# Two attentions on bf16 parts packed by transfers, rewritten as fp32 products over 32-row groups with P transposed on TensorE

**Profiler page.** The page is one execution under the profiler, slowest core; times in us unless marked ns, Lnnn a source line. Parts: engine busy times, 40 slices in busy tenths (PEclk is TensorE's granted clock), DMA queues, the critical chain, the costliest instruction groups (busy, mean ns, idle before and its releaser), DMA issues.

```text
span 81.0 us, 1471 instructions; the slowest of 8 cores (73.8 to 81.0 us)
## 1 busy us (share of the span) xinstructions
PE 68.1 (84%) x511; PEld 50.1 (62%) x511; DVE 37.0 (46%) x103; ACT 33.2 (41%) x82; POOL 17.7 (22%) x34
## 2 busy tenths in 40 slices
PE   4957963939999608999999999999999999999560
PEld 1322943827988306355677999888777666857330
DVE  4544019902006996353751633178698622316220
ACT  1503110730632502064954563442488986302500
POOL 7195002250079790067000200000000000000000
PEclk9999999999999995558999999999999999999999
DMA  0879965179999999600199993000000000000002
GB/s 16 243 116 278 251 192 146 46 149 117 122 268 400 400 304 267 188 0 0 42 152 115 115 118 39 0 0 4 0 8 0 0 0 8 0 0 0 0 0 57
DMA packets 4696, 8.42 MB, mean 104 GB/s; under 512 B 725, under 2 KB 2853, under 8 KB 4434
## 3 DMA queue, kind: packets, MB, share of 16 engines
q1 hardware_dynamic: 4322, 8.05, 44.1%
q0 software_dynamic: 96, 0.26, 2.7%
q10 hardware_dynamic: 272, 0.03, 0.3%
HBM read 6.29 MB, written 0.11 MB: 79 GB/s over the span
## 4 chain that ended last, share of the span: by engine, by line
PE 64%; DMA 15%; DVE 9%; SPq 5%; issue 2%; ACT 1%; DVEq 0%
DMA wv_sb<-wv 15%; PE ringA L664 11%; PE ringV L664 7%; PE pvb L776 6%; SPq L277 5%; PE ringA L880 5%; DVE mxd_sa L593 4%; PE ringV L826 4%; PE ringA L759 4%; PE ringA L736 3%; PE ringA L815 3%; PE ringV L713 3%; PE ringA L863 2%; PE ringV L927 2%; PE ringV L783 2%
## 5 line engine op out<-in xcount | busy, mean ns | idle before, releaser
L585 DVE TENSOR_REDUCE mx_x<-ringV 112x1 f32<-112x375 f32 x16 | 8.0, 543 | 3.5 <-PE ringV L826 3.2
L446 ACT ACTIVATE pT<-ringA 125x448 f32<-125x448 f32 (+1 forms) x16 | 8.0, 544 | 0.5 <-PE ringA L749 0.3
L664 PE MATMUL ringA<-yT_sb,wkT_sb 128*128 128x188 f32 (+1 forms) x16 | 5.5, 528 | 2.1 <-DMA wkT_sb<-wkT 2.1
L688 PE MATMUL pvb<-warm 128*128 128x512 bf16 x12 | 5.4, 590 | 1.2 <-DVE warm L519 1.2
L664 PEld LDWEIGHTS ringA<-yT_sb,wkT_sb 128*128 128x128 f32 x16 | 4.8, 333 | 2.3 <-DMA yT_sb<-yT 2.3
L330 POOL TENSOR_TENSOR rstd<-veps,half 112x1 f32<-112x1 f32 (+1 forms) x3 | 2.0, 669 | 15.8 <-DVE veps L497 15.8
L581 DVE TENSOR_REDUCE mx_sa<-ringV 112x4 f32<-112x448 f32 x4 | 2.5, 620 | 5.3 <-PE ringV L728 5.3
L664 PE MATMUL ringV<-xsT,wkv_sb 128*128 128x375 f32 x8 | 4.7, 724 | 0.0
L664 PE MATMUL ringA<-x3T,w_sb 128*128 128x112 f32 x32 | 4.6, 276 | 0.0
L826 PE MATMUL ringV<-k_pack,q_pack 96*112 96x375 bf16 x16 | 4.5, 330 | 0.1
L736 PE MATMUL ringA<-identb,mxd_sa 112*8 112x112 bf16 x16 | 2.0, 269 | 3.0 <-DVE mxd_sa L595 3.0
(11 more groups left out here) (161 smaller groups left out, 136.0 us busy)
## 6 DMA issues: line engine op xcount, KB each, us to landing
w_sb<-w SPq DMA_DIRECT2D x2, 1024.0 KB, 11.4
k_pack<-k_part SPq DMA_DIRECT2D x6, 187.5 KB, 6.8
wqk_sb<-wqk SPq DMA_DIRECT2D x1, 512.0 KB, 6.3
wkv_sb<-wkv SPq DMA_DIRECT2D x1, 512.0 KB, 11.2
qk_pack<-qk_part SPq DMA_DIRECT2D x4, 128.0 KB, 5.9
wproj_sb<-wproj SPq DMA_DIRECT2D x2, 256.0 KB, 10.6
wq_sb<-wq SPq DMA_DIRECT2D x2, 256.0 KB, 7.6
y_in<-y SPq DMA_DIRECT2D x1, 375.0 KB
```

The costliest lines, as they stand in the source:

```text
L446: act.activation(pT[0:n, slot[0] % PT, :], t[0:n, 0:G * T], ACT.Exp, scale=SCALE).then_inc(a_emptied, 1)
L585: dve.tensor_reduce(mx[a][:, h:h + 1], tile(s)[0:T, 0:J], AX.X, ALU.max).then_inc(v_emptied, 1)
L664: last = mm(t, wt[:, c, c0:c0 + P], rhs[:, c, :], start=(c == 0), stop=(c == CC - 1))
L688: mm(pvb[:, 0, :], warm[:, 0:P], warm[:, :], start=True, stop=True)
```

**Old kernel.**

- time, median of 2 runs: 84.32 us (83.81 to 84.83)
- the profiled execution: 83.07 us
- its span on the slowest core: 81.0 us (cores 73.8 to 81.0)
- TensorE busy, products / weight loads: 68.1 / 50.1 us
- VectorE / ScalarE / GpSimd busy: 37.0 / 33.2 / 17.7 us
- moved by DMA: 8.42 MB, of it 6.29 MB read from HBM
- TensorE busy in 20 to 30 us, 30 to 35 us: 7.69 of 10, 4.28 of 5 us
- TensorE busy in 45 to 52, 52 to 60, 60 to 65, 65 to 70 us: 7.00 of 7, 7.91 of 8, 5.00 of 5, 4.89 of 5 us
- granted clock in 30 to 35, 35 to 40 us; elsewhere: 0.53, 0.79; 1.00
- q2 ends, layer 1's residual product ends, by the chain: 49.4, 71.3 us

**Reference program.**

```python
# layer 0
scale = C ** (-0.5)
x = _layernorm(tgt, ln1_g, ln1_b)
q, k, v = (_heads(t) for t in jnp.split(x @ sa_wqkv, 3, axis=-1))
wei = jnp.einsum('bhtd,bhsd->bhts', q, k) * scale
wei = jnp.where(causal[None, None], wei, NEG_INF)
wei = jnp.where(tgt_padding_mask[:, None, None, :], NEG_INF, wei)
wei = jax.nn.softmax(wei, axis=-1)
sa_out = _merge(jnp.einsum('bhts,bhsd->bhtd', wei, v)) @ sa_wproj + sa_bproj
result = tgt + sa_out
xq = _layernorm(result, ln2_g, ln2_b)
xs = _layernorm(src, ln2_g, ln2_b)
k2, v2 = (_heads(t) for t in jnp.split(xs @ ed_wkv, 2, axis=-1))
q2 = _heads(xq @ ed_wq)
wei2 = jax.nn.softmax(jnp.einsum('bhtd,bhjd->bhtj', q2, k2) * scale, axis=-1)
result = result + _merge(jnp.einsum('bhtj,bhjd->bhtd', wei2, v2)) @ ed_wproj + ed_bproj
h = jax.nn.relu(_layernorm(tgt, ln3_g, ln3_b) @ ff_w1 + ff_b1)
result = result + (h @ ff_w2 + ff_b2)
# layer 1, x = result of layer 0, y = src
q = x @ Wq.T + bq;  k = y @ Wk.T + bk;  v = y @ Wv.T + bv
scores = jnp.where(mask == 0, -1e9, q @ k.T)
return jax.nn.softmax(scores, axis=-1) @ v + x
```

**Change tried.**

- q, k, q2 and k2 stay fp32. Scores are fp32 products over a group of 32 rows, which hold two heads; q is written twice, with the rows of one of the two heads set to zero by a factor `par`, which also holds the scale. Four groups of rows go to four banks.
- The mask is written into the four banks by ScalarE ahead of the self-attention's scores, which are added to it.
- Scores are computed once. VectorE takes the negated maximum, ScalarE takes the exponential with it as bias (in two of the self-attention's groups VectorE subtracts it first, and one exponential takes all four heads), and TensorE transposes P in fp32; the transposed tile is copied to SBUF.
- Layer 1 projects q from the residual behind layer 0, in place of z and of the bias product; the mask is applied by a predicated copy.
- Eight named banks take the place of the rings, and each engine has an order of its own. Who empties a tile is given tile by tile. The packing transfers go; wqk is loaded as wq and wk, y in two transfers, wv ahead of wkv2.
- The last FFN product gives [rows, channels]; the sum with the residual is transposed.

```diff
-STEPS = [s.strip() for s in """
-    x_stats, warm 8, x_hat, x_T, warm 2, identb, y_stats, q, y_bias, k, sel, hide, w, y_hat, k1 0 1, k1 1 0, v,
...
+PE_ORDER = """
+    warm x_T.1 x_T.0 q.0 k.0 q.1 k.1 sa_s.0 v sa_s.1 y_T.0 sa_s.2 y_T.1 sa_s.3 k2.1.0 v2.0 k2.0.0 sa_t.1
+    k2.0.1 sa_t.0 up.0 k2.1.1 sa_t.2 sa_t.3 sa_v.0 sa_v.1 sa_v.2 up.1 sa_n.0 sa_n.1 sa_v.3 sa_n.2 up.5 sa_n.3
+    sa_aT.0 dn.0 sa_aT.1 proj.0 up.6 proj.1 up.2 up.7 v2.2 up.3 up.4 v2.1 r_T.0 r_T.1 dn.1 q2.0 q2.1 dn.2
+    k1.0.0 x_s.1 dn.3 k1.1.0 x_t.1.3 k1.1.1 k1.0.1 x_s.0 x_t.1.1 x_t.1.2 res_T v1.0 x_t.0.0 x_t.0.1 x_s.2
+    x_t.0.3 x_t.1.0 v1.1 x_t.0.2 v1.2 x_t.2.1 x_t.2.2 x_s.3 x_t.2.0 x_t.2.3 x_v.1 x_v.0 x_t.3.3 x_t.3.1 x_n.0
+    x_n.1 x_t.3.0 x_t.3.2 x_v.2 x_v.3 x_n.2 x_aT.0 x_n.3 proj2.0 x_aT.1 proj2.1 q1.0 q1.1 r2 s1.0 s1.1 pT out""".split()
...
+BANKS = [t.split() for t in (
+    "sa_s.0 sa_n.1 sa_aT.1 q2.1 x_s.1.0 x_s.0.0 x_s.2.0 x_s.3.0 q1.0",
...
+            load("x", x_in[:, :], x)
+            load_weight("wq", wq)
+            load_weight("wk", wk)
+            load("y", y_rows[0:HEAVY, :], y_d[0:HEAVY, :])
+            load("y", y_rows[HEAVY:JC, :], y_d[HEAVY:JC, :])
...
+                if kind == "sa_m":
+                    act.copy(psum[0:T, where[t], 0:G * T].rearrange("p (r t) -> p r t", r=G),
+                             hide[:, :].unsqueeze(1).to_broadcast([T, G, T])).then_inc(sa_masked[n], 1)
...
+                    dve.tensor_scalar(z[:, n, 0, :], src[:, 0:T], par[:, 0:1], None, ALU.mult)
+                    dve.tensor_scalar(z[:, n, 1, :], src[:, 0:T], par[:, 1:2], None, ALU.mult)\
+                       .then_inc(emptied[where[t]], 1)
...
+                        last = mm(psum[0:T, b, T * n:T * n + T], qz[rows(p), c, e, :], kT[rows(p), c, :],
+                                  start=False, stop=(s == SA_LAST), skip_group_check=True)
...
+                dve.tensor_tensor(sa_d[:, n, :, :], take(t)[0:T, 0:G * T].rearrange("p (r t) -> p r t", r=G),
+                                  sa_neg[:, n, :].unsqueeze(2).to_broadcast([T, G, T]), ALU.add)\
+                   .then_inc(emptied[where[t]], 1)
...
-                    for p in range(3):
-                        for l in range(2):
-                            last = mm(by_l[:, l, :, :], sel[:, p, 2 * g + l, :, :].rearrange("p r d -> p (r d)"),
-                                      q2_part[:, p, :, :], start=(p == l == 0), stop=(p == 2 and l == 1))
...
-                    mm(t[0:T, 0:J], qpack["x"][0:KD, h, c, 0:T], k2pack[0:KD, key2(g, i):key2(g, i) + J],
-                       start=True, stop=True).then_inc(v_filled, 1)
...
+                if kind == "x_s":
+                    for p in range(G):
+                        t = opened(f"{s}.{p}")
+                        mm(t[0:T, 0:J], q2z[rows(p), c, e, :], k2T[rows(p), c, :], start=True, stop=True)\
+                            .then_inc(filled[where[f"{s}.{p}"]], 1)
+                if kind == "x_t":
+                    for j in range(NJ):
+                        last = tr(t[0:JC, T * j:T * j + T], x_p[:, n, p, JC * j:JC * j + JC], identf[0:T, 0:T])
+                    last.then_inc(filled[where[s]], 1)
+                if kind == "x_v":
+                    for j in range(NJ):
+                        for p in range(G):
+                            last = mm(t[rows(p), 0:T], v2aug[:, j, head(n, p), :], x_pT[:, n, p, j, :],
+                                      start=(j == 0), stop=(j == NJ - 1))
...
+                    act.activation(x_p[:, n, p, :], psum[0:T, where[t], 0:J], ACT.Exp, bias=x_neg[:, n, p:p + 1])\
+                       .then_inc(emptied[where[t]], 1)
...
-                    project(t[:, 0:hi - lo], wq1, P * g, k1T[:, :, lo:hi]).then_inc(a_filled, 1)
...
+                if kind == "q1":
+                    after("proj2")
+                    once.wait_ge(loaded["wqT"], 16)
+                    t = opened(s)
+                    project(t[:, 0:T], wqT, P * n, x2T).then_inc(filled[where[s]], 1)
...
+                    last = mm(t[0:T, 0:J], q1T[:, n, :], k1T[:, n, :], start=(n == 0), stop=(n == CC - 1))
...
+                    dve.copy_predicated(s1[:, :], mk_in[:, :], t[0:T, 0:J]).then_inc(emptied[where["s1"]], 1)
```

More of the change, by code:

```diff
@@ new lines, with bank_table @@
+POOL_ORDER = """
+    x_rs y_rs xb r_rs""".split()
+BANKS = [t.split() for t in (
[10 rows of a table added]
+)]
+FILLS = {"sa_s": 2}
+SA_LAST = [s for s in PE_ORDER if s.startswith("sa_s.")][-1]
+PROJ_FIRST = [s for s in PE_ORDER if s.startswith("proj.")][0]
+PROJ2_FIRST = [s for s in PE_ORDER if s.startswith("proj2.")][0]
+def bank_table():
+    where, fills, cleared = {}, {}, {}
+    for b, tiles in enumerate(BANKS):
+        total = 0
+        for n, t in enumerate(tiles):
+            total += FILLS.get(t.split(".")[0], 1)
+            where[t], fills[t], cleared[t] = b, total, n + 1
+    return where, fills, cleared
@@ L87, in build_program, with head, rows, __init__ @@
+def head(r, p):
+    return (r // 2) * (P // D) + 2 * p + r % 2
+def rows(p):
+    return slice(W * p, W * p + W)
+class Once:
+    def __init__(self, engine):
+        self.engine, self.most = engine, {}
+    def wait_ge(self, semaphore, n):
+        if self.most.get(semaphore.name, 0) < n:
+            self.most[semaphore.name] = n
+            self.engine.wait_ge(semaphore, n)
 def build_program(nc):
@@ new lines, in build_program @@
+        filled = [sem(f"filled_{b}") for b in range(8)]
+        emptied = [sem(f"emptied_{b}") for b in range(8)]
+        loaded = {n: sem(f"{n}_loaded") for n in (
+            "x", "y", "yT", "cols", "pad", "mask", "row0", "row1", *weights)}
+        warm_set, ident_zeroed, ident_set, half_set = (sem(n) for n in ("warm_set", "ident_zeroed", "ident_set", "half_set"))
+        causal_zeroed, causal_set, hide_set = (sem(n) for n in ("causal_zeroed", "causal_set", "hide_set"))
+        parity_set, par_set, bsum_set, xb_set = (sem(n) for n in ("parity_set", "par_set", "bsum_set", "xb_set"))
@@ new lines, in build_program @@
+        sa_max_set = [sem(f"sa_max_set_{p}") for p in range(G)]
+        sa_exp_set = [sem(f"sa_exp_set_{p}") for p in range(G)]
+        sa_rs_set = [sem(f"sa_rs_set_{p}") for p in range(G)]
+        x_max_set = [sem(f"x_max_set_{r}") for r in range(G)]
+        x_rs_set = [sem(f"x_rs_set_{r}") for r in range(G)]
+        s1_max_set, l1p_set, l1rs_set = sem("s1_max_set"), sem("l1p_set"), sem("l1rs_set")
+        result_set, stored = sem("result_set"), sem("stored")
+        x_max_nth = {}
+        for s in DVE_ORDER:
+            if s.startswith("x_mx."):
+                r = s.split(".")[1]
+                x_max_nth[s] = 1 + sum(m.split(".")[1] == r for m in x_max_nth)
@@ L312, in _ @@
+            load_weight("wq2", wq2)
+            load_weight("w2", w2)
+            load_weight("wvT", wvT)
+            load_weight("wproj2", wproj2)
+            load_weight("wqT", wqT)
+            load("mask", mk_in[:, :], mask)
+            load_row(1)
             sp.wait_ge(result_set, 1)
@@ new lines, in _ @@
+            dve.tensor_scalar(par[:, :], parity[:, :], SCALE, None, ALU.mult).then_inc(par_set, 1)
+            for s in DVE_ORDER:
+                kind, *args = s.split(".")
+                n = int(args[0]) if args else 0
+                if kind == "hide":
+                    once.wait_ge(loaded["pad"], 16)
+                    once.wait_ge(causal_set, 1)
+                    dve.scalar_tensor_tensor(out=hide[:, :], in0=padu[:, :], scalar=MASKED, in1=causal[:, :],
+                                             op0=ALU.mult, op1=ALU.add).then_inc(hide_set, 1)
+                if kind == "x_st":
+                    once.wait_ge(loaded["x"], 16)
+                    stats_of("x", [x_in[:, :]], T, 0)
+                if kind == "r_st":
+                    once.wait_ge(emptied[where["proj"]], cleared["proj"])
+                    stats_of("r", [res[:, :]], T, 1)
+                if kind == "y_st":
+                    once.wait_ge(loaded["y"], 32)
+                    stats_of("y", [y_in[:, j, :] for j in range(NJ)], JC, 2)
+                if kind == "x_ag":
+                    aggregate("x", 1, T, 0)
+                if kind == "r_ag":
+                    aggregate("r", 1, T, 1)
+                if kind == "y_ag":
+                    aggregate("y", NJ, JC, 2)
+                if kind == "x_ep":
+                    add_eps("x", 1, T, 0)
+                if kind == "r_ep":
+                    add_eps("r", 1, T, 1)
+                if kind == "y_ep":
+                    add_eps("y", NJ, JC, 2)
+                if kind == "x_hat":
+                    once.wait_ge(rstd_set["x"], 1)
+                    dve.tensor_scalar(xhat[:, :], x_in[:, :], mv[0:T, 0, 0:1], rstd[0:T, 0:1],
+                                      ALU.subtract, ALU.mult).then_inc(x_hat_set, 1)
+                if kind == "r_hat":
+                    once.wait_ge(rstd_set["r"], 1)
```

(178 more changed lines are left out.)

1046 lines of the change are left out of this document (410 added, 636 removed), and 9 rows, old and new, of the table BANKS.

**Outcome.** The edit saved 11.1% of the run time.

The changed kernel takes 74.21 us (median of 11 runs, 73.59 to 74.71), the kernel before 84.35 us (median of 10 runs, 82.71 to 86.48). By these medians it is 10.1 us less; the ratio is 0.8895, with a 95% interval of 0.8832 to 0.8959, which is about 9.2 us less. The ratios, and the experiments' times where it shifts them by more than 0.2 us, leave out executions in which the cores of one die ran longer at a lower clock.

What follows compares the result with a forecast made beforehand. TensorE was taken to bound the kernel for most of its length, 68.1 of 81.0 us busy. The sum was 84.3 - 5 - 3.5 + 1 = 76.8 us, called 76.5 us with an earlier score start, range 71 to 82.5.

Steps and rivals of the forecast that it cites:

- Step one: Self-attention: without packing and the separate maxima products, about 3 us of wait and 2 us of slow products go, 5 us.
- an earlier start of the scores: Self-attention: first scores no longer wait for packing; may give a little more, taking the sum from 76.8 to 76.5 us.
- Step two: Cross-attention: TensorE gains some 5 us from work removed less work added, of which 3.5 us are kept as shortening.
- gone: selection, maxima products, transposed scores: Cross-attention on TensorE: 2.6 us of selection, 4.5 us of maxima products and 4.1 us of transposed scores go.
- gone: z products: Cross-attention on TensorE: about 3.3 us of z products go.
- come: 16 score products, row groups side by side: Cross-attention: 16 fp32 products of 375 columns on 32 rows, 3 us if the four row groups run side by side.
- come: 48 transposes: Cross-attention on TensorE: 48 transposes at 0.10 us each are added, 5 us.
- come: q and residual work: Cross-attention on TensorE: about 1.5 us of q and residual work is added.
- the strongest rival of the prediction: Cross-attention: row groups run serially, 10 us instead of 3, and transposes and copies wait; about 87 us; chance of slower 0.08.
- 24 us of evacuation over two engines: Cross-attention: maxima, copies and exponentials take some 24 us, 12 us on each engine, under the stage's 21 us.
- Step three: Serial tail: q projected after the residual adds about 1.5 us, less a bias product of 0.6 us: 1 us longer.
- the bias product of 0.6 us: Serial tail: this product goes, set against about 1.5 us for projecting q after the residual.

**Why the prediction was right, and which of its steps were not.**

The prediction was 76.5 us with a range of 71 to 82.5 us, by a self-attention 5 us shorter, a cross-attention 3.5 us shorter and a tail 1 us longer. The time measured, 74.2 us, is inside the range. Direction and rough size held, but that the sum came so near is luck: two errors cancel. The part up to the second layer norm gained twice what was forecast, and the step on the cross-attention had the wrong sign.

**The main cause.** The gain lies in the self-attention stage: the packing transfers went, with the loads that stood behind them, and so did the second pass for the maxima. Call "front" all up to the second layer norm's first transpose and "back" the rest. The front is 10.1 us shorter (medians of eight cores, 44.0 to 33.9 us), the back 3.1 us longer. The self-attention cost 10.7 us of front in the kernel before (44.0 with it, 33.3 without) and 3.8 us in the changed one (33.9 and 30.1), so 6.9 of the 10.1 us are its own. With only the packing transfers left out, the kernel before took 78.8 us, against 84.6 us beside it, and its front 41.2 us; with only the maxima pass left out it got slower, 85.6 us; with both out it took 75.2 us, front 38.5 us. So these two together give 5.5 of the 10.1 us of front, and the maxima pass gives its share only once the packing is gone. The packing costs more than itself: every later load, from the projection's weights to the mask, is issued by SyncE behind its waits. Without it w1, the first weights of the FFN, is issued at 7.2 to 9.9 us, with it at 18.7 to 22.4 us.

**Step one, "the wait for the maxima and the slow clock behind it, 5 us".** The mechanism was real on some cores. On cores 2, 3 and 7 TensorE waited 2.7, 3.0 and 2.7 us for the maxima, as the profile of the slowest core, core 3, had shown; on core 3 the clock behind it was granted at 0.56 from 31 to 38 us. The prediction took this one core for the kernel. On cores 1, 4, 5 and 6 another wait ended the front, 0.9 to 2.4 us for the normalised residual, and the page of core 3 could not show it. With the maxima taken but not waited for, the kernel before took 82.4 us, no less than the fastest of its unaltered runs beside it (82.1 us). Two waits of core 4 of the kernel before:

```profile
PE ringA L669 <- DVE rhat L503: 2.4, 1, 2.4
...
PE ringA L736 <- DVE mxd_sa L595: 1.5, 2, 1.0
```

and its GpSimd:

```profile
40.02 1.18 POOL L386 TENSOR_SCALAR is_zero<-mk_in 112x375 f32<-112x375 int32 x1 [10.32 <-DMA mk_in<-mask]
...
42.54 0.52 POOL L389 TENSOR_SCALAR keep<-is_zero 112x375 f32<-112x375 f32 x1
43.03 0.56 POOL L330 TENSOR_TENSOR rstd<-veps,half 112x1 f32<-112x1 f32 x1
```

The mask landed at 40.0 us, GpSimd needed three instructions for it, and the layer norm's power stood behind them. Its own input had been ready. This is why taking the maxima away alone gave nothing: all eight cores then ran into this wait, for 3.8 to 7.0 us, and the slow clock behind it made the back 2.3 us longer. The term that the sum missed is the packing with the loads behind it: 5.8 us by the medians of the kernel before without it and with it (78.8 and 84.6 us), 4.2 us by the spans of their slowest cores. The prediction gave it 0.3 us, as an earlier start of the scores that "may give a little more", and did not name the loads.

The changed kernel issues its loads without a wait for the packing between them. SyncE on its core 5:

```profile
9.20 0.59 SPq L263 DMA_DIRECT2D w_sb<-w  x1
...
12.96 0.43 SPq L263 DMA_DIRECT2D mk_in<-mask  x1
```

w1 is issued at 9.2 us, against 19.4 us before (core 3). Held back until k was out of PSUM, the same loads made the changed kernel about 3 us slower (77.1 us, one execution). The Trainium skill, in "DMA: Bandwidth & Descriptors", section "Anatomy of one DMA — SWDGE (gpsimd) path", says that DMA engines do not wait on semaphores and that the wait happens on the issuing sequencer before dispatch. The traces agree: with the packing's waits ahead of them on SyncE w1 and the mask are issued 8 to 10 us later. And the mask left GpSimd: it is now applied at the end by one predicated copy on VectorE, 0.58 us.

**Step two, "the cross-attention 3.5 us shorter".** Wrong in sign: from q2 to the residual product it took 21.9 us before and 23.1 us after on the slowest cores. In this stretch TensorE was busy 21.7 us before and 22.2 us after, each moment counted once, in place of the 5 us less that was forecast. Taken apart in the same way:

| | forecast us | in the stretch us |
|---|---|---|
| gone: selection, maxima products, transposed scores | 11.2 | 2.3 + 3.0 + 3.0 = 8.3 |
| gone: products that carry the negated maxima | 0 | 1.0 |
| gone: z products | 3.3 | 1.5 |
| come: 16 score products, row groups side by side | 3 | 3.3 |
| come: 48 transposes | 5 | 6.5 |
| come: q and residual work | 1.5 | 0.2, the rest in the tail |
| moved in: k of layer 1, two more tiles of v | 0 | 2.5 + 1.8 |
| moved out: half of the FFN's second product | 0 | 2.2 |

Smaller differences, 0.8 us less in sum, are left out.

What went was oversized, by busy times in which products overlap (the 16 maxima products, 4.5 us in the row, filled 3.0 us) and by z products of which half lay ahead of the stretch. The transposes were undersized by 1.5 us. The products of k of layer 1 used to fill the waits of the opening, and now lie here. The score products came out as priced. Computed over all 128 rows instead they took 10.1 us, and the kernel 79.9 us, so the strongest rival of the prediction, row groups one after another, was a real danger of some 6 us. The Trainium skill, in "TensorEngine Tiling (Array Packing)", section "Key Properties", says that tiles operate independently and can load and multiply in parallel; the 3.04 times measured here, 0.83 against 2.52 us for four products, agrees.

The rest is waiting: TensorE stood 0.9 us in the stretch, against 0.2 us before. The prediction set 24 us of evacuation over two engines, 12 us each, against a stage of 21 us; but the order makes TensorE wait for a particular tile, and the chain of the changed kernel passes through ScalarE twice:

```profile
44.75 0.44 ACT x_pT L442
45.19 1.42 ACT x_p L437 x3
...
53.00 0.44 ACT x_pT L442
53.44 1.41 ACT x_p L437 x3
```

**Step three, "the tail 1 us longer".** Right in sign, too small. From the end of the residual product to the end of the last product it went from 7.0 us (71.3 to 78.2) to 9.1 us (60.8 to 70.0). The residual's evacuation, 0.4 us, and the projection of q, 1.15 us, now stand in it, and the bias product of 0.6 us is gone, as predicted. The rest is in the main the last product, in the chain of the changed kernel:

```profile
65.18 0.71 ACT l1p L456 x2
...
65.93 0.59 PE psum L910 x3
...
66.55 0.45 ACT p1T L458
...
67.04 2.91 PE psum L918 x6
```

and of the kernel before:

```profile
76.69 1.53 PE ringV L927 x6
```

The same three products took 2.91 us at a granted clock of 0.50, against 1.53 us at 1.00. So it was on seven of the eight cores; on core 0 they took 1.55 us, and its back was 35.7 us, against 37.0 to 37.1 us. Before, two tiles of v were computed while VectorE and ScalarE did the softmax; now they lie earlier, TensorE stands 2.0 us ahead of the transposes of P, and the clock falls before the last product. That the v tiles would have kept it up is argued, not tried.

**What stays open.** The 3.2 us by which the fronts differ without any self-attention was not taken apart; the other order, the mask work taken off GpSimd and the shares of v2 and FFN moved are all in it. Nor were the 1.4 us that the self-attention gained beyond the packing and the maxima pass. Leaving out the packing also removes TensorE's direct wait for the packed q and k (0.9 to 1.7 us on five cores of the kernel before); how much of the 4 to 6 us is that and how much the late loads was tried only on the changed kernel. And since the cores of the kernel before ended their fronts in different waits, the share of each wait in the slowest core's time may change from run to run.

**What to carry to other kernels.**

When a change takes transfers out of a queue, price what stands behind them in that queue, not only the transfers: here leaving them out gave 4 to 6 us of the 10, against a term of nearly nothing. When the cores of one program differ by 7 us, read the waits of several cores before naming the one that counts; taking away the wait of the slowest core alone may only uncover the next. A row's busy time counts stretches in which products overlap; price what goes by the time that it fills in its stage. And work moved out of a serial tail can leave TensorE idle and at half clock for what follows.

**What the runs showed of the hardware that was not expected.**

A VectorE conversion of 112x4 elements from SBUF to SBUF took 0.18 us alone, and where it overlapped a GpSimd memset it did not end before the memset did. Kernel before, core 3, VectorE:

```profile
27.77 2.59 DVE L593 TENSOR_SCALAR mxd_sa<-mx_sa 112x4 bf16<-112x4 f32 x1
```

and GpSimd:

```profile
27.73 2.59 POOL L370 MEMSET k_pack<- 8x3000 f32 x1 [0.41 <-POOL bsum L364]
```

Both end at 30.3 to 30.4 us, and on all eight cores the conversion ended 0.03 to 0.05 us behind the memset. With the packing left out the same pair lies at 28.04 and 28.00 us (core 7), 2.59 us each. The 2.60 us that the prediction took for the price of the conversion was this overlap. On the three cores where it hit the second group of heads (2, 3 and 7) TensorE waited 2.7 to 3.0 us for the maxima, on the five where it hit a later group 1.4 us at the longest.

In the changed kernel VectorE's mask tile stood ahead of the first normalisation and waited for a load of 12 KB that landed 7.58 us after its issue. TensorE's first transposes began at 10.6 us instead of 5.7 us (slowest cores), and the clock was granted at half up to about 17 us. With the mask tile put behind the normalisation the kernel took 72.4 us, 1.8 us less, though the clock was at half there too for some 5 us.
